# Second feed-forward: two accumulators for the scattered expert results, and a pass that joins them

## The chip, the cores and the metric

The kernel runs on one core of one Trainium2 chip. The metric is the device time of one execution in microseconds (us). Three runs of the kernel before gave a median of 1460.26 us (1459.17 to 1460.59). One more execution was taken with the profiler; all rows below are of that one.

## The reference

An audio tower of five parts over 16 items of 250 tokens and 256 features (4000 tokens): a cosine transform with a projection, an attention of 16 heads, a feed-forward with one of 8 experts per token, an attention with decay, and a feed-forward with 4 of 32 experts per token. Each part after the first adds to its input. The change lies in the last part, whose core is:

```python
logits = x @ gate_w.T
topk_w, topk_idx = jax.lax.top_k(softmax(logits), 4)
topk_w = topk_w / topk_w.sum(-1, keepdims=True)
...
gu = jnp.einsum('ech,ehi->eci', buf[:, :C], w_gate_up)          # C = 256 slots for each expert
expert_out = jnp.einsum('eci,eih->ech', silu_and_mul(gu), w_down)
routed = zeros_like(x).at[t_s].add(expert_out[e_s, slot] * gate)
return routed + silu_and_mul(x @ shared_w_gate_up) @ shared_w_down
```

A token is chosen by four experts, so its output row gets four additions from four different experts, besides the row that the shared expert and the stages before it make.

## The kernel before, in words

One program for the five engines, in four stages that follow one another: `stage_attention0`, `stage_ffn0`, `stage_attention1`, `stage_ffn1`. Each stage is one block in which every engine has its own list of instructions; semaphores order them, and at the end of a block all engines meet.

*First feed-forward (`stage_ffn0`).* Tokens are sorted by expert into tiles of 128 rows, and 39 tiles run through a ring of three buffers. SP (the queue that issues the plain DMAs) loads a tile (L1095) and stores a result (L1099). Between them it clears what a later stage needs: `xe`, the rows sorted for the second feed-forward, with 16 writes of 530 KB from a tile of zeros (L1106). Eleven of them stand in the loop over the tiles; after the loop come five more, then two writes of zeros to the last 256 rows of the output (L1121), and only then the loads and stores of the last six tiles. At the end SP waits for all of these.

*Second attention (`stage_attention1`).* POOL scatters every token's normalized row, with its weights, experts and number, into `xe` in DRAM (four scatters for each half of an item). At its start SP clears the semaphores of the last stage; at its end SP writes the 4000 rows of the output that hold everything but the routed experts (L1403).

*Second feed-forward (`stage_ffn1`).* 32 experts of 256 slots follow one another. For expert e:
- SP loads its 256 rows (L1879), its up weights (L1880) and its down weights (L1882) into a ring of four buffers (`RING`). The load of e waits until TensorE has done the down product of e-4.
- TensorE turns the rows (`turn`, L1899), makes gate and up products (`up`, L1909) and the down product (`down`, L1917). Its order is turn e+4, up e+3, down e+2.
- ScalarE copies the turned rows out of PSUM (L1946) and applies silu (L1952).
- VectorE works out weight and destination row of each slot (`weigh`, L1981 to L1990; empty slots get a row of the 256 behind the tokens), multiplies gate and up (`product`, L1996), and multiplies the down product by the weights into `yo` (`result`, L2004). Its order is weigh e+1, product e+1, result e.
- POOL adds the 256 rows of `yo` to the rows of the output in DRAM with two indirect DMAs of 128 rows with `compute_op=ALU.add` (`scatter`, L2041), after a tiny instruction on a scrap tile that serves as a marker (L2039).

Two scatters may meet in the same output row, as a token is in four experts, so they are kept one after the other: the scatter of e waits until the scatter of e-1 has landed. The semaphore `added[0]` counts the landings of even experts, `added[1]` those of odd ones:

```python
pool.wait_ge(y_set, e + 1)
if r % 2:
    pool.wait_ge(added[0], 8 * CT * (e + 1))
elif not (isinstance(e, int) and e == 0):
    pool.wait_ge(added[1], 8 * CT * e)
```

`yo` has two buffers, so `result` of e waits until the scatter of e-2 has landed (L2003). SP ends the program when all scatters have landed (L1890).

Of the kernel before, what the change touches and what calls it, by code (L numbers as in the profile page):

```python
# [4 lines left out]
F32 = mybir.dt.float32  # L5
# [4 lines left out]
ALU = mybir.AluOpType  # L10
# [19 lines left out]
ROW = D + 2 * TOPK + 1  # L30
OUTROWS = 1 + B * N + CAP1
I1 = 128

# [89 lines left out]
def stage_attention0(nc, g, x, w):  # L123

    ctx = ExitStack()
    with ctx:
# [563 lines left out]
        def _(pool):  # L690
# [48 lines left out]
            for b in range(B - 2, B + 1):  # L739
                body(Step(b // 2, b % 2))  # L740
def stage_ffn0(nc, g, w, xs, ys, xe, out):

    ctx = ExitStack()
    with ctx:  # L744
# [335 lines left out]
        def _(sp):  # L1080
# [37 lines left out]
            for n in range(TILES0 // RING - 2, FILLS):  # L1118
                clear(n)
            for t in range(CAP1 // 128):  # L1120
                sp.dma_start(out[OUTROWS - 128 * (t + 1):OUTROWS - 128 * t, :], zero[:, 0:D]).then_inc(cleared, 16)  # L1121
# [4 lines left out]
            for r in range(RING):  # L1126
                sp.wait_ge(y_out[r], 16 * (TILES0 // RING))
            sp.wait_ge(cleared, 16 * (FILLS + CAP1 // 128))

# [690 lines left out]
FFN1_SEMS = """x_in0 x_in1  # L1820
x_in2 x_in3 w_in0 w_in1 w_in2 w_in3 added0 added1
t_full t_out gu_full gs_set a_set dn_full y_set
weighing weighed placed marked zeroed base_out dumps_set"""


def stage_ffn1(nc, g, w, xe, out):


    ctx = ExitStack()
    with ctx:  # L1830
        def sb(name, shape, dt=F32):
            return ctx.enter_context(nc.sbuf_tensor("d_" + name, shape, dt))
# [19 lines left out]
        xT = sb("xT", [128, 2, DC, CAP])  # L1852
        yo = sb("yo", [128, 2, CT, D])
        hit = sb("hit", [128, 2, CT, K])
# [9 lines left out]
        w_in = sems("w_in0 w_in1 w_in2 w_in3")  # L1864
        added = sems("added0 added1")
        t_full, t_out, gu_full, gs_set, a_set, dn_full, y_set = sems("t_full t_out gu_full gs_set a_set dn_full y_set")
# [5 lines left out]
        def _(sp):  # L1872
# [13 lines left out]
            with sp.Fori(1, E // RING) as i:  # L1886
                for r in range(RING):
                    load(RING * i + r, r)
            for r in range(2):
                sp.wait_ge(added[r], 16 * CT * E // 2)  # L1890

# [76 lines left out]
        def _(dve):  # L1968
# [4 lines left out]
            def weigh(e, r, i):  # L1973
# [12 lines left out]
                dve.tensor_tensor(part[:, p, :, :], hit[:, p, :, :], tag[:, :, 0:K], ALU.mult).then_inc(weighing, 1)  # L1986
                dve.wait_ge(weighing, 3 * e + 2)
                dve.tensor_tensor(dest[:, r, :], free[:, p, :], tag[:, :, 2 * K], ALU.add).then_inc(placed, 1)
                dve.wait_ge(weighing, 3 * e + 3)
# [7 lines left out]

            def result(e, r):
                dve.wait_ge(dn_full, e + 1)
                dve.wait_ge(weighed, e + 1)  # L2000
                dve.wait_ge(placed, e + 1)
                if not (isinstance(e, int) and e < 2):
                    dve.wait_ge(added[r % 2], 8 * CT * (e - r % 2))  # L2003
                dve.tensor_tensor(yo[:, r % 2, :, :], pdn[r % 2][:, :].rearrange("p (t d) -> p t d", t=CT),  # L2004
                                  gate[:, r, :].unsqueeze(2).broadcast_to([128, CT, D]), ALU.mult).then_inc(y_set, 1)
# [5 lines left out]
            def steps(i):  # L2011
                for r in range(RING):
                    e, r1 = RING * i + r, (r + 1) % RING
                    last = isinstance(e, int) and e == E - 1
                    if not last:
                        weigh(e + 1, r1, i + (r + 1) // RING)
                        product(e + 1, r1)
                    result(e, r)

            steps(0)  # L2020
            with dve.Fori(1, E // RING - 1) as i:
                steps(i)
            steps(E // RING - 1)

        @block.gpsimd
        def _(pool):
# [3 lines left out]

            def scatter(e, r):

                pool.wait_ge(y_set, e + 1)
                if r % 2:
                    pool.wait_ge(added[0], 8 * CT * (e + 1))  # L2035
                elif not (isinstance(e, int) and e == 0):
                    pool.wait_ge(added[1], 8 * CT * e)
                wait_for(pool, marked, e)
                pool.tensor_tensor(scrap[0:1, 4:5], scrap[0:1, 0:1], scrap[0:1, 1:2], ALU.add).then_inc(marked, 1)  # L2039
                for t in range(CT):  # L2040
                    pool.indirect_dma_start(out[:, :], bass.IndirectOffsetOnAxis(ap=dest[:, r, t:t + 1], axis=0),  # L2041
                                            yo[:, r % 2, t, :], None, bounds_check=OUTROWS - 1, oob_is_err=True,
                                            compute_op=ALU.add).then_inc(added[r % 2], 16)

            for e in range(RING):
                scatter(e, e)
            with pool.Fori(1, E // RING) as i:  # L2047
                for r in range(RING):
                    scatter(RING * i + r, r)

# [9 lines left out]
def audio_tower(nc, x, w, out):  # L2060
    ctx = ExitStack()
    with ctx:
# [11 lines left out]
        g.attention1_in = g.sem("attention1_in")  # L2074
        xe = nc.dram_tensor("xe", (E1 * CAP1, ROW), F32, kind="Internal").ap()
        xs = nc.dram_tensor("xs", (E0 * XROWS, D), F32, kind="Internal").ap()
        ys = nc.dram_tensor("ys", (128 * TILES0, D), F32, kind="Internal").ap()
# [7 lines left out]
        g.dcst = sb("dcst", [HT, C_END2])  # L2085
        stage_ffn0(nc, g, w, xs, ys, xe, out)
        stage_attention1(nc, g, w, ys, xe, out)
        stage_ffn1(nc, g, w, xe, out)

# [56 lines left out]
```

## Time and profile before

| | us |
|---|---|
| median of three runs | 1460.26 |
| the profiled execution | 1463.06 |
| its span in the trace | 1461.2 |
| busy in the span: PE / DVE / ACT / POOL | 1161.8 / 786.0 / 657.5 / 903.5 |

The span runs from the first to the last thing that the profiler recorded; the 1.9 us between it and the profiled execution's time lie around it. The last stage begins with the loads at 1210 us and takes the last sixth of the span. In the rows that follow, PE is TensorE's matmul, PEld its weight load, DVE VectorE, ACT ScalarE, SPq the queue of SP. A row of a timeline gives start and length in us, the engine, the line, what is written <- what is read, and in brackets how long the engine was idle before and what released it.

### The profile page before, as it was taken

The page shows a single profiled execution, that of the slowest core. Times are in us where ns is not written, and L with a number is a line of the kernel's source. Part 1 is how long each engine was busy: PE and PEld are TensorE (multiplying, and loading weights), DVE is VectorE, ACT ScalarE, POOL GpSimd, SP SyncE. Part 2 cuts the span into 40 slices and gives each one's busy share as a digit, 9 for nine tenths or more (in the row PEclk, how much of TensorE's full clock was granted, in tenths as well). Part 3 has the DMA queues.
Part 4 walks back from the last instruction along what each step waited for, and adds up shares of the span by engine and source line. Part 5 has one row for each costly group of instructions (what it writes and reads, how often), then busy time and mean ns, then how long its engine had stood idle before and what let it go on. Part 6 is the DMA issues. An engine that isn't in the chain of part 4 may idle for free. (4 is left out here: it accounts for less than half of the span.)

```text
span 1461.2 us, 26247 instructions
## 1 busy us (share of the span) xinstructions
PE 1161.8 (80%) x7200; PEld 915.4 (63%) x7201; DVE 786.0 (54%) x3499; ACT 657.5 (45%) x1872; POOL 903.5 (62%) x923
## 2 busy tenths in 40 slices
PE   5689999999999999867749967888878596565651
PEld 3367777777777777646636656777767485454440
DVE  2577777777777777637833314666665542222221
ACT  2177777777777777741113324544445211111110
POOL 0498889998999999826710004778877621444444
PEclk9799999999999999995569988999998798888885
DMA  3100000000000000016234441222210025665653
GB/s 126 55 16 15 15 16 14 14 14 14 14 15 19 23 0 1 1 37 222 57 97 157 168 163 38 59 78 77 62 31 8 3 87 171 138 130 124 131 108 37
DMA packets 87669, 93.29 MB, mean 64 GB/s; under 512 B 25755, under 2 KB 77525, under 8 KB 87356
## 3 DMA queue, kind: packets, MB, share of 16 engines
q1 hardware_dynamic: 53820, 67.09, 14.2%
q0 software_dynamic: 33792, 25.52, 9.6%
q8 instruction: 26, 0.43, 0.1%
q14 instruction: 31, 0.25, 0.1%
HBM read 51.96 MB, written 48.65 MB: 69 GB/s over the span
## 5 line engine op out<-in xcount | busy, mean ns | idle before, releaser
L472 ACT ACTIVATE pr<-sm,nmax 125x125 f32<-125x125 f32 (+1 forms) x512 | 224.6, 443 | 3.9 <-DVE nmax L616 3.7
L712 POOL TENSOR_TENSOR pr<-pr,rinv 125x250 f32<-125x250 f32 (+1 forms) x256 | 203.1, 815 | 16.7 <-DVE rinv L623 16.7
L700 POOL TENSOR_TENSOR rot<-rot,cst 128x500 f32<-128x500 f32 x128 | 150.4, 1175 | 71.2 <-DVE rot L634 69.4
L1796 POOL DMA_INDIRECT xe<-c_xr,c_rowi x128 | 154.8, 1210 | 39.0 <-issue 38.0
L616 DVE CUSTOM_DVE_ANT_0 sm<-Sp,cst 125x125 f32<-125x125 f32 (+1 forms) x512 | 150.0, 349 | 46.7 <-issue 46.7
L479 ACT COPY prT<-PT 125x750 f32<-125x750 f32 x128 | 100.7, 787 | 128.7 <-PE PT L340 128.7
L340 PEld LDWEIGHTS PT<-cst,pr 125*125 125x125 f32 x768 | 93.3, 188 | 52.3 <-issue 50.7
L340 PE MATMUL PT<-cst,pr 125*125 125x125 f32 x768 | 116.6, 288 | 9.9 <-POOL pr L712 9.6
L331 PE MATMUL Sp<-kT,qT 64*125 64x125 f32 (+1 forms) x1024 | 117.0, 347 | 0.2 <-DVE nmax L616 0.2
L2041 POOL DMA_INDIRECT out_dram<-d_yo,d_dest x64 | 99.2, 1549 | 27.6 <-issue 27.6
L2004 DVE TENSOR_TENSOR d_yo<-d_pdn,d_gate 128x512 f32<-128x512 f32 x32 | 22.1, 691 | 165.3 <-DMA out_dram<-d_yo,d_dest 165.2
L1917 PE MATMUL d_pdn<-d_wdn,d_a 128*128 128x256 f32 x128 | 48.5, 516 | 78.4 <-DVE d_a L1996 78.4
L369 PE MATMUL Pj<-wo,oT 128*125 128x256 f32 x768 | 102.7, 283 | 1.4 <-DVE oT L601 1.4
L369 PEld LDWEIGHTS Pj<-wo,oT 128*125 128x125 f32 x768 | 99.0, 188 | 5.7 <-DVE oT L601 1.6
L472 ACT ACTIVATION_READ_ACCUMULATOR pr<-sm,nmax 125x1 f32 x512 | 97.2, 190 | 0.0
L353 PE MATMUL O<-prT,v 125*64 125x250 f32 x512 | 82.4, 399 | 13.3 <-DVE oT L601 11.1
L634 DVE STREAM_SHUFFLE rot<-gen 128x500 f32<-128x500 f32 x128 | 92.6, 723 | 0.0
L1917 PEld LDWEIGHTS d_pdn<-d_wdn,d_a 128*128 128x128 f32 x128 | 28.7, 245 | 93.8 <-DVE d_a L1996 78.0
L319 PE MATMUL gen<-zA,wA 128*128 128x250 f32 x256 | 78.7, 330 | 7.7 <-DVE wB L595 7.4
L705 POOL TENSOR_TENSOR qT<-qT,rot 128x500 f32<-128x500 f32 x64 | 81.3, 1270 | 5.0
L1800 POOL MEMSET c_scrap<- 1x2 f32 x1 | 0.1, 90 | 134.8 <-POOLq L744 134.8
L705 POOL TENSOR_TENSOR kT<-kT,rot 128x500 f32<-128x500 f32 x64 | 80.0, 1250 | 5.0
(286 smaller groups left out, 2788.1 us busy)
## 6 DMA issues: line engine op xcount, KB each, us to landing
xe<-b_zero SPq DMA_DIRECT2D x16, 530.0 KB, 2.8
d_x<-xe SPq DMA_DIRECT2D x32, 265.0 KB, 3.4
d_wgu<-in_L_ffn_w_gate_up_dram SPq DMA_DIRECT2D x32, 256.0 KB, 3.7
xin<-in_x_dram SPq DMA_DIRECT2D x16, 500.0 KB, 3.4
b_xg<-xs SPq DMA_DIRECT2D x39, 128.0 KB, 2.0
ys<-b_yo SPq DMA_DIRECT2D x39, 128.0 KB, 1.7
b_w<-in_L_ffn_W_dram SPq DMA_DIRECT2D x16, 256.0 KB, 5.7
d_wdn<-in_L_ffn_w_down_dram SPq DMA_DIRECT2D x32, 128.0 KB, 4.0
```

The source lines that it names most:

```text
L331: mm = pe.matmul(S[0:HT, hd, at:at + HT * (it + 1)], qT[r, s.par, t, at:at + HT], kT[r, s.par, t, 0:HT * (it + 1)], start=True, stop=True)
L340: mm = pe.transpose(PT[0:HT, hd, HT * j:HT * j + HT], pr[:, t % 2, hd, HT * j:HT * j + HT], ident[0:HT, 0:HT])
L369: mm = pe.matmul(P[0:HT, D * it:D * it + D], oT[:, x_part, grp % 2, c, HT * it:HT * it + HT], wo[:, y_part, 2 * grp + c, :], start=(grp + ...
L472: e = act.activation(pr[:, t % 2, hd, c], sm[:, t % 2, hd, c], ACT.Exp, bias=nmax[:, t % 2, it, hd:hd + 1], scale=-1.0, accum_out=sums[:, ...
L479: act.copy(prT[:, :, :], PT[0:HT, :, 0:3 * HT]).then_inc(pt_out, 1)
L616: e = dve.tensor_tensor_reduce(sm[:, t % 2, hd, c], S[0:HT, hd, c], cst[0:HT, C_MASK + HT * (1 - it):C_MASK + N], -HD ** -0.5, 3e38, ALU.a ...
L634: dve.stream_shuffle(rot[:, k % 2, :], gen[bank][:, 0:2 * N], [(i + 16) % 32 for i in range(32)]).then_inc(emptied[bank], 1)
L700: pool.tensor_tensor(turned, turned, cst[:, C_SIN:C_SIN + N].unsqueeze(1).broadcast_to([128, 2, N]), ALU.mult).then_inc(rot_set, 1)
L705: pool.tensor_tensor(to, to, turned, ALU.add).then_inc(roped, 1)
L712: e = pool.tensor_tensor(part, part, rinv[:, t % 2, :, it:it + 1].broadcast_to([HT, 2, HT * (it + 1)]), ALU.mult)
L1796: pool.indirect_dma_start(xe[:, :], bass.IndirectOffsetOnAxis(ap=rowi[:, par, it, c:c + 1], axis=0), xr[:, par, it, :], None, bounds_check ...
L2041: pool.indirect_dma_start(out[:, :], bass.IndirectOffsetOnAxis(ap=dest[:, r, t:t + 1], axis=0), yo[:, r % 2, t, :], None, bounds_check=OUT ...
```

## The change

Even experts still add into the output; odd ones add into `acc`, a second array of 4608 rows in DRAM, which is cleared in the first feed-forward by nine more writes of 512 KB in SP's queue. The scatter of e now waits for the landing of e-2, the last one that wrote the same array. `yo` gets four buffers, with one semaphore for each of the four places of the ring. `result` no longer waits for a landing; instead `weigh` of e+1 waits for the scatter of e-3, which read the `dest` that it is about to write. When all scatters have landed, SP and VectorE join the two arrays: 4096 rows in eight chunks of 512 rows, each loaded from both arrays (4 KB runs, 512 KB per load), added by VectorE and stored to the output, with buffers for four chunks; a chunk from the fifth on is loaded only after the store that empties its buffer has landed.

```diff
@@ -29,6 +29,8 @@
 ZROWS = 4
 ROW = D + 2 * TOPK + 1
 OUTROWS = 1 + B * N + CAP1
+ACCROWS = 4608
+JOINED = 128 * 32
 I1 = 128
 
 
...
@@ -1117,6 +1119,9 @@
                 clear(i)
             for n in range(TILES0 // RING - 2, FILLS):
                 clear(n)
+            for n in range(ACCROWS // 512):
+                sp.dma_start(acc[512 * n:512 * n + 512, :].rearrange("(p a) d -> p (a d)", a=4),
+                             zero[:, 0:4 * D]).then_inc(cleared, 16)
             for t in range(CAP1 // 128):
                 sp.dma_start(out[OUTROWS - 128 * (t + 1):OUTROWS - 128 * t, :], zero[:, 0:D]).then_inc(cleared, 16)
             for s in range(TILES0 - 2 * RING, TILES0):
@@ -1125,7 +1130,7 @@
                 store(s, s % RING)
             for r in range(RING):
                 sp.wait_ge(y_out[r], 16 * (TILES0 // RING))
-            sp.wait_ge(cleared, 16 * (FILLS + CAP1 // 128))
+            sp.wait_ge(cleared, 16 * (FILLS + ACCROWS // 512 + CAP1 // 128))
 
         @block.tensor
         def _(pe):
@@ -1818,12 +1823,13 @@
             for par in range(2):
                 pool.wait_ge(scattered[par], 16 * 2 * K * (B // 2))
 FFN1_SEMS = """x_in0 x_in1
-x_in2 x_in3 w_in0 w_in1 w_in2 w_in3 added0 added1
+x_in2 x_in3 w_in0 w_in1 w_in2 w_in3 added0 added1 added2 added3
+even_in0 even_in1 even_in2 even_in3 odd_in0 odd_in1 odd_in2 odd_in3 joined stored
 t_full t_out gu_full gs_set a_set dn_full y_set
 weighing weighed placed marked zeroed base_out dumps_set"""
 
 
-def stage_ffn1(nc, g, w, xe, out):
+def stage_ffn1(nc, g, w, xe, acc, out):
 
 
     ctx = ExitStack()
@@ -1850,7 +1856,11 @@
         wgu = sb("wgu", [128, RING, DC, 2 * I1])
         wdn = sb("wdn", [I1, RING, D])
         xT = sb("xT", [128, 2, DC, CAP])
-        yo = sb("yo", [128, 2, CT, D])
+        yo = sb("yo", [128, RING, CT, D])
+        CHUNKS, HELD = 8, 4
+        WIDE = JOINED // 128 // CHUNKS * D
+        even = sb("even", [128, HELD, WIDE])
+        odd = sb("odd", [128, HELD, WIDE])
         hit = sb("hit", [128, 2, CT, K])
         part = sb("part", [128, 2, CT, K])
         dump = sb("dump", [128, CT])
@@ -1862,7 +1872,9 @@
 
         x_in = sems("x_in0 x_in1 x_in2 x_in3")
         w_in = sems("w_in0 w_in1 w_in2 w_in3")
-        added = sems("added0 added1")
+        added = sems("added0 added1 added2 added3")
+        even_in, odd_in = sems("even_in0 even_in1 even_in2 even_in3"), sems("odd_in0 odd_in1 odd_in2 odd_in3")
+        joined, stored = sems("joined stored")
         t_full, t_out, gu_full, gs_set, a_set, dn_full, y_set = sems("t_full t_out gu_full gs_set a_set dn_full y_set")
         weighing, weighed, placed = sems("weighing weighed placed")
         marked, zeroed, base_out, dumps_set = sems("marked zeroed base_out dumps_set")
@@ -1886,8 +1898,28 @@
             with sp.Fori(1, E // RING) as i:
                 for r in range(RING):
                     load(RING * i + r, r)
-            for r in range(2):
-                sp.wait_ge(added[r], 16 * CT * E // 2)
+            for r in range(RING):
+                sp.wait_ge(added[r], 16 * CT * E // RING)
+
+            def chunk(rows, c):
+                return rows[1:1 + JOINED, :].rearrange("(p a) d -> p a d", p=128)[:, 4 * c:4 * c + 4, :]
+
+            def wide(buf, c):
+                return buf[:, c % HELD, :].rearrange("p (a d) -> p a d", a=4)
+
+            def store(c):
+                sp.wait_ge(joined, c + 1)
+                sp.dma_start(chunk(out, c), wide(even, c)).then_inc(stored, 16)
+
+            for c in range(CHUNKS):
+                if c >= HELD:
+                    store(c - HELD)
+                    sp.wait_ge(stored, 16 * (c - HELD + 1))
+                sp.dma_start(wide(even, c), chunk(out, c)).then_inc(even_in[c % HELD], 16)
+                sp.dma_start(wide(odd, c), chunk(acc, c)).then_inc(odd_in[c % HELD], 16)
+            for c in range(CHUNKS - HELD, CHUNKS):
+                store(c)
+            sp.wait_ge(stored, 16 * CHUNKS)
 
         @block.tensor
         def _(pe):
@@ -1985,6 +2017,8 @@
                 dve.wait_ge(weighing, 3 * e + 1)
                 dve.tensor_tensor(part[:, p, :, :], hit[:, p, :, :], tag[:, :, 0:K], ALU.mult).then_inc(weighing, 1)
                 dve.wait_ge(weighing, 3 * e + 2)
+                if not (isinstance(i, int) and i == 0):
+                    dve.wait_ge(added[r], 16 * CT * i)
                 dve.tensor_tensor(dest[:, r, :], free[:, p, :], tag[:, :, 2 * K], ALU.add).then_inc(placed, 1)
                 dve.wait_ge(weighing, 3 * e + 3)
                 dve.tensor_reduce(gate[:, r, :], part[:, p, :, :], AX.X, ALU.add).then_inc(weighed, 1)
@@ -1995,13 +2029,11 @@
                     dve.wait_ge(dn_full, e - 1)
                 dve.tensor_tensor(a[:, r % 2, :], pgu[r % 2][:, CAP:2 * CAP], gs[:, r % 2, :], ALU.mult).then_inc(a_set, 1)
 
-            def result(e, r):
+            def result(e, r, i):
                 dve.wait_ge(dn_full, e + 1)
                 dve.wait_ge(weighed, e + 1)
                 dve.wait_ge(placed, e + 1)
-                if not (isinstance(e, int) and e < 2):
-                    dve.wait_ge(added[r % 2], 8 * CT * (e - r % 2))
-                dve.tensor_tensor(yo[:, r % 2, :, :], pdn[r % 2][:, :].rearrange("p (t d) -> p t d", t=CT),
+                dve.tensor_tensor(yo[:, r, :, :], pdn[r % 2][:, :].rearrange("p (t d) -> p t d", t=CT),
                                   gate[:, r, :].unsqueeze(2).broadcast_to([128, CT, D]), ALU.mult).then_inc(y_set, 1)
 
             dve.wait_ge(dumps_set, CT)
@@ -2015,12 +2047,17 @@
                     if not last:
                         weigh(e + 1, r1, i + (r + 1) // RING)
                         product(e + 1, r1)
-                    result(e, r)
+                    result(e, r, i)
 
             steps(0)
             with dve.Fori(1, E // RING - 1) as i:
                 steps(i)
             steps(E // RING - 1)
+            for c in range(CHUNKS):
+                dve.wait_ge(even_in[c % HELD], 16 * (c // HELD) + 16)
+                dve.wait_ge(odd_in[c % HELD], 16 * (c // HELD) + 16)
+                dve.tensor_tensor(even[:, c % HELD, :], even[:, c % HELD, :], odd[:, c % HELD, :],
+                                  ALU.add).then_inc(joined, 1)
 
         @block.gpsimd
         def _(pool):
@@ -2028,25 +2065,26 @@
             pool.wait_ge(zeroed, 1)
             pool.wait_ge(base_out, 16 * B)
 
-            def scatter(e, r):
-
+            def scatter(e, r, i):
+
+                into = acc if r % 2 else out
                 pool.wait_ge(y_set, e + 1)
-                if r % 2:
-                    pool.wait_ge(added[0], 8 * CT * (e + 1))
-                elif not (isinstance(e, int) and e == 0):
-                    pool.wait_ge(added[1], 8 * CT * e)
+                if r >= 2:
+                    pool.wait_ge(added[r - 2], 16 * CT * (i + 1))
+                elif not (isinstance(i, int) and i == 0):
+                    pool.wait_ge(added[r + 2], 16 * CT * i)
                 wait_for(pool, marked, e)
                 pool.tensor_tensor(scrap[0:1, 4:5], scrap[0:1, 0:1], scrap[0:1, 1:2], ALU.add).then_inc(marked, 1)
                 for t in range(CT):
-                    pool.indirect_dma_start(out[:, :], bass.IndirectOffsetOnAxis(ap=dest[:, r, t:t + 1], axis=0),
-                                            yo[:, r % 2, t, :], None, bounds_check=OUTROWS - 1, oob_is_err=True,
-                                            compute_op=ALU.add).then_inc(added[r % 2], 16)
+                    pool.indirect_dma_start(into[:, :], bass.IndirectOffsetOnAxis(ap=dest[:, r, t:t + 1], axis=0),
+                                            yo[:, r, t, :], None, bounds_check=OUTROWS - 1, oob_is_err=True,
+                                            compute_op=ALU.add).then_inc(added[r], 16)
 
             for e in range(RING):
-                scatter(e, e)
+                scatter(e, e, 0)
             with pool.Fori(1, E // RING) as i:
                 for r in range(RING):
-                    scatter(RING * i + r, r)
+                    scatter(RING * i + r, r, i)
 
 class Shared:
     pass
@@ -2073,6 +2111,7 @@
         g.back = sb("back", [HT, NT], U32)
         g.attention1_in = g.sem("attention1_in")
         xe = nc.dram_tensor("xe", (E1 * CAP1, ROW), F32, kind="Internal").ap()
+        acc = nc.dram_tensor("acc", (ACCROWS, D), F32, kind="Internal").ap()
         xs = nc.dram_tensor("xs", (E0 * XROWS, D), F32, kind="Internal").ap()
         ys = nc.dram_tensor("ys", (128 * TILES0, D), F32, kind="Internal").ap()
         stage_attention0(nc, g, x, w)
...
```

## Rows read from the trace of the kernel before

**Rows 1.** Waits from 1225 to 1461 us: who waited, for whom, us in total, times, longest.

```profile
DVE d_yo L2004 <- DMA out_dram<-d_yo,d_dest: 165.2, 30, 6.9
```

**Rows 2.** Instructions by line, 1225 to 1461 us: count, busy, mean ns, idle before.

```profile
L2041 POOL DMA_INDIRECT out_dram<-d_yo,d_dest x64 | 99.2, 1549 | 27.6 <-issue 27.6
L2004 DVE TENSOR_TENSOR d_yo<-d_pdn,d_gate 128x512 f32<-128x512 f32 x32 | 22.1, 691 | 165.3 <-DMA out_dram<-d_yo,d_dest 165.2
L1996 DVE TENSOR_TENSOR d_a<-d_pgu,d_gs 128x256 f32<-128x256 f32 x31 | 13.2, 424 | 5.6 <-ACT d_gs L1952 5.2
L2039 POOL TENSOR_TENSOR d_scrap<-d_scrap 1x1 f32<-1x1 f32 x32 | 5.9, 184 | 113.1 <-DMA out_dram<-d_yo,d_dest 59.3 <-issue 36.0 <-DVE d_yo L2004 17.7
```

**Rows 3.** Timeline of POOL, 1205 to 1462 us: start, length, instruction, [idle before].

```profile
1228.17 0.22 POOL L2039 TENSOR_TENSOR d_scrap<-d_scrap 1x1 f32<-1x1 f32 x1 [17.70 <-DVE d_yo L2004]
...
1237.33 0.18 POOL L2039 TENSOR_TENSOR d_scrap<-d_scrap 1x1 f32<-1x1 f32 x1 [4.87 <-issue]
...
1339.76 0.18 POOL L2039 TENSOR_TENSOR d_scrap<-d_scrap 1x1 f32<-1x1 f32 x1 [2.27 <-DMA out_dram<-d_yo,d_dest]
1340.47 1.55 POOL L2041 DMA_INDIRECT out_dram<-d_yo,d_dest  x1 [0.53 <-issue]
...
1347.59 0.18 POOL L2039 TENSOR_TENSOR d_scrap<-d_scrap 1x1 f32<-1x1 f32 x1 [3.72 <-DMA out_dram<-d_yo,d_dest]
...
1452.04 0.18 POOL L2039 TENSOR_TENSOR d_scrap<-d_scrap 1x1 f32<-1x1 f32 x1 [2.26 <-DMA out_dram<-d_yo,d_dest]
...
1454.61 1.54 POOL L2041 DMA_INDIRECT out_dram<-d_yo,d_dest  x1 [0.30 <-issue]
```

**Rows 4.** DMA queues, 1226 to 1425 us: packets, MB, share of 16 engines.

```profile
q1 hardware_dynamic: 19264, 18.61, 31.0%
q0 software_dynamic: 7769, 7.08, 29.5%
```

**Rows 5.** Windows: length, busy PE, PEld, DVE, ACT, POOL, PEclk, DMA share, GB/s.

```profile
850.00:855.00 5.00, 2.19 (x10) 1.17 (x8) 1.18 (x3) 1.47 (x4) 0.00 (x0) 1.00 1.02 395
1240.00:1250.00 10.00, 7.59 (x37) 5.75 (x35) 1.60 (x7) 2.28 (x6) 4.72 (x4) 1.00 0.82 194
1250.00:1300.00 50.00, 31.14 (x112) 24.20 (x112) 11.32 (x49) 6.47 (x14) 22.97 (x21) 0.80 0.61 126
```

**Rows 6.** Timeline of POOL around 1010 us, in the second attention.

```profile
1009.79 1.30 POOL L1780 DMA_INDIRECT c_yg<-ys,c_idx  x1 [0.30 <-issue]
1011.12 0.18 POOL L1809 TENSOR_TENSOR c_scrap<-c_scrap 1x1 f32<-1x1 f32 x1
```

**Rows 7.** Timeline of TensorE at 1236 to 1239 us and at 1349 us.

```profile
1236.12 1.89 PE L1909 MATMUL d_pgu<-d_xT,d_wgu 128*128 128x256 f32 x8
1237.85 1.03 PE L1917 MATMUL d_pdn<-d_wdn,d_a 128*128 128x256 f32 x4
1238.71 0.60 PE L1899 MATMUL d_pT<-cst,d_x 128*128 128x128 f32 x4
...
1349.31 2.08 PE L1917 MATMUL d_pdn<-d_wdn,d_a 128*128 128x256 f32 x4 [4.56 <-DVE d_a L1996]
```

**Rows 8.** DMA issues of the whole run: count, KB each, median us to landing.

```profile
xe<-b_zero SPq DMA_DIRECT2D x16, 530.0 KB, 2.8
d_x<-xe SPq DMA_DIRECT2D x32, 265.0 KB, 3.4
xin<-in_x_dram SPq DMA_DIRECT2D x16, 500.0 KB, 3.4
```

**Rows 9.** Timeline of SP and TensorE, 840 to 880 us, first feed-forward.

```profile
846.28 5.50 SPq L1106 DMA_DIRECT2D xe<-b_zero  x6
851.83 2.54 SPq L1121 DMA_DIRECT2D out_dram<-b_zero  x2
855.74 0.35 SPq L1095 DMA_DIRECT2D b_xg<-xs  x1
...
857.80 0.69 PE L1141 MATMUL b_pxT<-cst,b_xg 128*128 128x128 f32 x2 [5.50 <-DMA b_xg<-xs]
```

More of the change, by code:

```diff
@@ L740, in _, with stage_ffn0 @@
                 body(Step(b // 2, b % 2))
-def stage_ffn0(nc, g, w, xs, ys, xe, out):
+def stage_ffn0(nc, g, w, xs, ys, xe, acc, out):
     ctx = ExitStack()
@@ L2085, in audio_tower @@
         g.dcst = sb("dcst", [HT, C_END2])
-        stage_ffn0(nc, g, w, xs, ys, xe, out)
+        stage_ffn0(nc, g, w, xs, ys, xe, acc, out)
         stage_attention1(nc, g, w, ys, xe, out)
-        stage_ffn1(nc, g, w, xe, out)
+        stage_ffn1(nc, g, w, xe, acc, out)
 _INS = ["x", "L0_tok_W", "L0_tok_b", "L0_tok_alpha", "L0_attn_w_q", "L0_attn_w_kv", "L0_attn_w_out",
```

## Prediction

> **What bounds the kernel now.** I read the waits of the last stage first, then its instructions by line, then POOL's timeline, because the change touches the second feed-forward, which runs from 1210 us to the end. The waits say that VectorE stood 165.2 us at L2004, waiting for scatters into the output to land [rows 1]. By line, POOL's two scatters per expert (64 at 1549 ns) are 99.2 us of work, and the marker at L2039 was preceded by 113.1 us of idle time, of which 17.7 us is the wait for the first result [rows 2]. The other 95.4 us over 31 intervals is 3.08 us per expert: the wait of expert e for the scatter of expert e-1 to land. POOL's timeline shows a cycle: marker 0.18, gap 0.53, scatter 1.55, gap 0.30, scatter 1.55, together 4.11 us [rows 2, 3, 6], then the wait, 2.27 us at its shorter and 3.72 to 4.87 us at its longer [rows 3]. The first marker starts at 1228.17, the 32nd at 1452.04: 223.9 us in 31 intervals, 7.22 us each. 4.11 + 3.08 makes 7.19, so POOL's work and the landing account for the whole stage. VectorE's 165.2 us waits for the same landings and is not a second cost. TensorE needs 0.60 + 1.89 + 1.03 = 3.5 us per expert at 2.4 GHz [rows 7] and is not the bound.
>
> **Part 1: two accumulators.** The wait for the previous expert goes; e now waits for e-2. What is late next has four candidates, per expert:
> - POOL's own work. A POOL instruction that waits for nothing follows a scatter after 0.03 us [rows 6], so 4.11 + 0.03 = 4.14 us.
> - The chain through one accumulator. Two periods must hold one POOL cycle and one landing wait L: (4.14 + L)/2. L of 3.72 gives 3.9 us, L of 4.87 gives 4.5 us [rows 3].
> - The 16 DMA engines. From 1226 to 1425 us (199 us) the scatters' queue took 29.5% and the loads' queue 31.0% [rows 4]; 27 experts were scattered and 28 loaded there, so 2.17 + 2.20 = 4.38 us of all 16 engines per expert. The fullest 10 us of this stage that I cut has a DMA share of 0.82, the clears at 850 us reach 1.02 [rows 5]: 4.38/0.82 = 5.3 us, 4.38/1.02 = 4.3 us.
> - The loads. The load of e+4 waits for the down product of e, lands after 3.4 us [rows 8], and turn, up and down follow: about 0.25 + 3.4 + 3.5 for two experts, 3.6 us each.
>
> Three of the four lie between 4.1 and 4.5 us, and work that shares so closely rarely reaches its floor. I take the DMA engines at a share of 0.93, about midway between 0.82 and 1.02: **4.7 us**. The last five scatters have no loads beside them and are taken at 4.14. So 26 x 4.7 + 5 x 4.14 = 142.9 us instead of 223.9: **-81 us**. Bounds: 31 x 4.14 = 128.3 (-95.5 us) and 26 x 5.34 + 20.7 = 159.5 (-64 us).
>
> The new wait stands in VectorE's weigh, for the scatter of e-3 ahead of expert e+1's rows. Queued behind it are the product of e+1 (0.42 us) and the result of e (0.69 us) [rows 2], and TensorE's down product waits for the first, POOL for the second. At 4.7 us the scatter of e-3 has landed 14.1 - 4.14 - 4.87 = 5.1 us before POOL is due for e: cover for the small work behind it. The four result buffers serve the same distance and cost nothing. TensorE's clock is cover too: from 1240 to 1250 us, 7.59 of 10 us busy, it had 2.4 GHz; from 1250 to 1300 us, 31.14 of 50 busy, the mean is 0.80 [rows 5], and at 1349 us, after a wait of 4.56 us, the same down product takes 2.08 instead of 1.03 us [rows 7]. At 4.7 us it would wait about 1.2 us per expert, so I expect the upper level; at the lower one an expert would cost it 7 us and the gain of that stretch would be gone.
>
> **Part 2: the pass that joins.** It starts when the last scatter has landed, where the kernel now ends, so all of it is on the path. Eight chunks move 524 KB three times: 12.6 MB. At the 395 GB/s of the clears, which also move 4 KB runs, with little else running [rows 5], one such transfer takes 1.33 us and all take 32 us. SP's order adds bubbles. Alone, 500 KB in the same form land after 3.4 us and a 530 KB write after 2.8 us [rows 8]. Eight loads: 3.4 + 7 x 1.33 = 12.7 us, store 0 behind them: 14.0. Then SP waits for each store to land before it loads the next chunk into its buffer: 3.4 + 1.33 + 1.33 (the next store queues behind the loads) = 6.1 us, three times: 32.3. The last loads land 4.7 us later (37.0), and behind them are four stores of 1.33: 42.3. The additions (128x1024; by the rows of 256 and 512 elements 0.69 + 2 x 0.27 = 1.2 us [rows 2]) lie beside transfers. With the last landing **+43 us**. Bounds: bytes and one landing, 35 us; nothing overlapped, 8 x (4.7 + 1.2 + 2.8) = 70 us.
>
> The Trainium skill, in "DMA: Bandwidth & Descriptors", section "Specifications", puts the HBM limit of a core at about 358 GB/s, which speaks for a longer pass: an estimate of 35 instead of 32 us for the bytes. The 395 GB/s in the clears' window disagree.
>
> **Part 3: clearing the second accumulator.** Nine writes of 512 KB are put into SP's queue of the first feed-forward, behind the clears of xe and ahead of the last tiles' loads and stores. Eight writes there already keep SP from 846.28 to 855.74 us, and TensorE stood 5.50 us until the next tile came [rows 9]. So nothing hides more: 4.72 MB / 395 GB/s = **+12 us**. Bounds: SP's pace at the six clears (5.50/6 = 0.92 us each [rows 9]) gives 8 us; the pace of the whole burst, 3.52 MB in 9.46 us, gives 13 us. Twelve more semaphores to clear on SP at the start of the second attention delay only two weight loads that are used after it: 0.
>
> **Sum.** -81 + 43 + 12 = -26 us. The profiled execution took 1463.06 us, 1461.2 of it span; it would take 1437. The median of the runs is 2.8 us lower, so I predict 1434 us. About 0.2% (3 us) is what a measurement can tell from no change.
>
> **Rivals.**
> - *POOL is the bound.* If the DMA engines give both queues what they need, the period is 4.14 us: -95.5 + 55 = -40, 1420 us. For it: the share passes 1.0 elsewhere [rows 5]. Against: DMA work per expert is more than 4.14 us.
> - *The DMA engines stay at 0.82.* Period 5.34 us: -64 + 55 = -9, 1451 us. For it: no 10 us cut of this stage is fuller. Against: in those 10 us the scatters waited for each other, so the share was not asked to rise.
> - *Slower: the landing grows.* Every scatter now meets loads and the other accumulator's scatter on the same engines. The chain (4.14 + L)/2 costs the 55 us that parts 2 and 3 add when the period is 5.70 us, that is from L = 7.3 us on. With L = 9 us the period is 6.6 us: 26 x 6.57 + 20.7 = 191.5, -32 + 55 = +23, 1483 us. For it: L rises from 2.27 to 3.72 and 4.87 us, as far as loads run beside it [rows 3]. Against: it would have to be half as long again as the longest of these.
> - *The change does not do what it says.* If scatters still followed one another (one queue generates all), the period stays 7.22 and the kernel pays 55 us: 1515 us. Against: on POOL a scatter is issued 0.30 us after the one before without waiting for its landing [rows 3, 6].
>
> On the third: the Trainium skill, same page, "Latency and other measured facts", gives HBM access 0.2 us on average and 2 us at high load and calls this most of a DMA's fixed cost. An estimate by it, 1.8 us on top of 4.87, is a period of 5.4 us and about 1452 us. No row here shows so long a wait.
>
> **Chances.** Forecast 0.45, POOL the bound 0.20, engines at 0.82 0.18, landing grows 0.14, no independence 0.03. The first two and most of the third are faster; the third with a long pass ends at no change or slower. Faster 0.81, within 0.2% 0.04, slower 0.15. The two lowest bounds together with 8 us give 1408, the three highest 1479; for 8 in 10 I take 1413 to 1458, which holds the first three cases.
>
> **What would show it.** Right: POOL's markers 4.5 to 5.0 us apart with waits under 1 us; VectorE without the wait at the result; a DMA share near 0.9 in the stage; about 43 us of loads and stores after the last scatter, with SP waiting for stores; TensorE idle some 17 us instead of 5.5 at the tile behind the clears. Wrong: markers over 5.7 us apart, a granted clock at the lower level through the stage, or a pass of 60 us.

## The result and the profile after

| | before | after |
|---|---|---|
| median, us | 1460.42 | 1415.53 (1411.21 to 1417.62) |
| profiled execution / its span, us | 1463.06 / 1461.2 | 1417.62 / 1415.8 |
| first marker to last, us | 223.87 | 125.67 |
| last marker to end of span, us | 9.16 | 54.52 |
| first marker at, us | 1228.17 | 1235.61 |

The ratio of after to before is 0.9687, 95% interval 0.9666 to 0.9708: 45 us faster, where 26 were forecast and the range reached from 2 to 47. The three last rows of the table make the span's difference: -98.2 + 45.4 + 7.4 = -45.4 us.

POOL's timeline of the kernel after (start, length, instruction, idle before) answers to [rows 3]:

```profile
1235.61 0.22 POOL L2077 TENSOR_TENSOR d_scrap<-d_scrap 1x1 f32<-1x1 f32 x1 [17.27 <-DVE d_yo L2036]
...
1285.42 0.18 POOL L2077 TENSOR_TENSOR d_scrap<-d_scrap 1x1 f32<-1x1 f32 x1 [0.34 <-DMA out_dram<-d_yo,d_dest]
1286.14 1.55 POOL L2079 DMA_INDIRECT out_dram<-d_yo,d_dest  x1 [0.54 <-issue]
1288.00 1.54 POOL L2079 DMA_INDIRECT out_dram<-d_yo,d_dest  x1 [0.30 <-DMA acc<-d_yo,d_dest]
1289.02 0.58 POOL L2077 TENSOR_TENSOR d_scrap<-d_scrap 1x1 f32<-1x1 f32 x1
...
1353.87 0.58 POOL L2077 TENSOR_TENSOR d_scrap<-d_scrap 1x1 f32<-1x1 f32 x1
...
1357.57 0.59 POOL L2077 TENSOR_TENSOR d_scrap<-d_scrap 1x1 f32<-1x1 f32 x1
...
1361.28 0.58 POOL L2077 TENSOR_TENSOR d_scrap<-d_scrap 1x1 f32<-1x1 f32 x1
...
1363.97 1.54 POOL L2079 DMA_INDIRECT acc<-d_yo,d_dest  x1 [0.30 <-issue]
```

The marker no longer stands behind 2.3 to 4.9 us of idle time; most rows have no bracket at all. 125.67 us in 31 intervals are 4.05 us each, and the last three intervals, with no loads beside them, are 3.70 us. Look at where the marker stands: at 1289.02 it starts 1.02 us after the second scatter's start at 1288.00, while that scatter's record still runs (it ends at 1289.54), and takes 0.58 instead of 0.18 us. It ends 0.06 us after the scatter's record, and where the next scatter's row in [rows 3] stands behind a gap of 0.53 us, such a marker is followed by one of 0.24 us.

The waits of the same stage (who, for whom, us in total, times, longest), which answer to [rows 1]:

```profile
DVE d_dest L2022 <- DMA acc<-d_yo,d_dest: 19.3, 13, 3.2
DVE d_dest L2022 <- DMA out_dram<-d_yo,d_dest: 16.6, 11, 2.1
POOL d_scrap L2077 <- issue: 2.3, 4, 1.0
POOL d_scrap L2077 <- DMA out_dram<-d_yo,d_dest: 1.3, 4, 0.5
```

VectorE's wait moved from the result to the destination rows in weigh and shrank from 165.2 to 35.9 us; POOL's idle time in front of a marker is 3.6 us in all, where it was 95.4.

Windows of two loaded stretches and one of the joining pass (columns as in [rows 5]):

```profile
1240.00:1290.00 50.00, 41.40 (x198) 33.03 (x196) 20.05 (x85) 12.00 (x25) 38.83 (x37) 0.97 1.01 225
1290.00:1340.00 50.00, 41.68 (x194) 33.84 (x192) 19.87 (x85) 11.62 (x24) 39.40 (x37) 0.93 1.01 228
1385.00:1395.00 10.00, 0.00 (x0) 0.00 (x0) 1.23 (x1) 0.00 (x0) 0.00 (x0) 0.50 0.79 254
```

The DMA share in the loaded stretches is 1.01, where the kernel before had 0.61; TensorE is at the upper clock level nearly throughout (0.97 and 0.93). In the pass the share is 0.79.

DMA issues from 1233 to 1338 us (count, KB, median us from issue to landing):

```profile
d_x<-xe SPq DMA_DIRECT2D x26, 265.0 KB, 4.3
out_dram<-d_yo,d_dest POOLq DMA_INDIRECT x26, 5.2
acc<-d_yo,d_dest POOLq DMA_INDIRECT x24, 5.7
```

A scatter now lands 5.2 to 5.7 us after its issue, a load of rows 4.3 us; [rows 8] has 3.4 for the load.

SP's timeline from the last scatter on:

```profile
1368.23 0.35 SPq L1918 DMA_DIRECT2D d_even<-out_dram  x1
...
1374.46 0.35 SPq L1912 DMA_DIRECT2D out_dram<-d_even  x1
1382.55 0.33 SPq L1918 DMA_DIRECT2D d_even<-out_dram  x1
...
1383.40 0.43 SPq L1912 DMA_DIRECT2D out_dram<-d_even  x1
1389.64 0.33 SPq L1918 DMA_DIRECT2D d_even<-out_dram  x1
...
1404.53 6.84 SPq L1912 DMA_DIRECT2D out_dram<-d_even  x4
```

and SP's waits in it:

```profile
SPq L1918 <- DMA out_dram<-d_even: 25.0, 4, 7.7
```

The pass begins at 1368.23. Each of the four later chunks is loaded only when a store has landed: the loads of chunks four to seven come 7.0 to 7.1 us apart, and SP stood 25.0 us for those four stores. From last marker to the end it is 54.52 us instead of 9.16: the pass costs 45.4 us.

SP and TensorE around the clears, which answer to [rows 9]:

```profile
846.23 5.49 SPq L1108 DMA_DIRECT2D xe<-b_zero  x6
851.76 11.53 SPq L1123 DMA_DIRECT2D acc<-b_zero  x9
863.33 2.52 SPq L1126 DMA_DIRECT2D out_dram<-b_zero  x2
867.26 0.35 SPq L1097 DMA_DIRECT2D b_xg<-xs  x1
...
869.35 0.69 PE L1146 MATMUL b_pxT<-cst,b_xg 128*128 128x128 f32 x2 [17.09 <-DMA b_xg<-xs]
```

Nine clears take SP 11.53 us; the load behind them starts 21.03 us after the burst began (9.46 before), and TensorE stood 17.09 us instead of 5.50. That is 11.6 us. The first marker of the last stage is only 7.4 us later, because the second attention, whose code is the same, took 4.2 us less in this execution (338.0 before, 333.8 here, from SP's first load of that stage to POOL's first instruction of the next).

### The profile page after: what moved, and what is told of

It is laid out like the page before. It is cut to its first block and busy times, and to the rows that moved or that the text cites. A ratio compares the mean times of both kernels' runs of the same rounds, so it can differ in the third digit from the quotient of the medians.

```text
span 1415.8 us, 26300 instructions
## 1 busy us (share of the span) xinstructions
PE 1130.5 (80%) x7200; PEld 894.8 (63%) x7201; DVE 796.8 (56%) x3507; ACT 656.9 (46%) x1872; POOL 901.4 (64%) x923
## 5 line engine op out<-in xcount | busy, mean ns | idle before, releaser
L333 PEld LDWEIGHTS Sp<-kT,qT 64*125 64x125 f32 x1024 | 66.3, 185 | 22.4 <-issue 22.4
L322 PE MATMUL gen<-zB,wB 128*128 128x250 f32 x256 | 66.9, 284 | 0.0
L1941 PE MATMUL d_pgu<-d_xT,d_wgu 128*128 128x256 f32 x256 | 66.5, 407 | 0.0
L321 PEld LDWEIGHTS gen<-zA,wA 128*128 128x128 f32 x256 | 50.0, 195 | 12.5 <-issue 5.5
```

What stands on the lines that cost most here:

```text
L321: pe.matmul(g[:, N * a:N * a + N], wA[:, col:col + 128], zA[:, par, :], start=True, stop=False)
L333: mm = pe.matmul(S[0:HT, hd, at:at + HT * (it + 1)], qT[r, s.par, t, at:at + HT], kT[r, s.par, t, 0:HT * (it + 1)], start=True, stop=True)
L1941: mm = pe.matmul(pgu[r % 2][:, CAP * n:CAP * n + CAP], wgu[:, r, c, I1 * n:I1 * n + I1], xT[:, r % 2, c, :], start=(c == 0), stop=(c == DC ...
```

## The experiments

Each kernel was timed beside the kernel before on its own chip; medians of the kernel before lay between 1457.5 and 1463.1 us there, so ratios are what is compared across sets.

**One chain again.** The scatter of e waits for e-1, all else as changed:

```diff
-                if r >= 2:
-                    pool.wait_ge(added[r - 2], 16 * CT * (i + 1))
+                if r >= 1:
+                    pool.wait_ge(added[r - 1], 16 * CT * (i + 1))
                 elif not (isinstance(i, int) and i == 0):
-                    pool.wait_ge(added[r + 2], 16 * CT * i)
+                    pool.wait_ge(added[RING - 1], 16 * CT * i)
```

> The changed kernel with one edit: the scatter of e waits for the landing of e-1 again, though they add into different arrays. Two arrays, four buffers, clears and the joining pass stay. Theory (the wait for the landing before was the cost, and two arrays are what allows to drop it): POOL's markers go from 4.05 back to about 7.2 us apart, 31 x 3.15 = +98 us, about 1513 us. Rival (the gain comes from the four buffers and from VectorE no longer waiting at the result): the markers stay near 4 us apart, about 1416 us.

Measured: 1529.71 us, ratio 1.0472 (1.0428 to 1.0515); markers 7.74 us apart. The theory holds: the wait for the scatter before was the cost. But the interval is 0.5 us longer than in the kernel before, which the next experiment shows alone.

**Four buffers alone.** The kernel before with `yo` of four buffers and the wait in weigh, one array, no clears, no pass (from the changed kernel: `into = out`, the waits of the diff above, clears and pass taken out).

> The kernel before with only the four result buffers, their four semaphores and the wait moved from the result to weigh: all scatters go into the output, the scatter of e waits for e-1, no second array, no clears of it, no joining pass. Theory: VectorE's 165 us of waiting was beside POOL's wait, so the time stays that of the kernel before, 1460 us within 3. Rival (VectorE's wait was on the path): up to 98 us less, 1362 us.

Measured: 1479.62 us, ratio 1.0116 (1.0079 to 1.0154). Both theories fell: it is 17 us *slower*, with markers 7.82 us apart instead of 7.22. The cause must lie in the landing, as POOL's own work is the same. The timelines of the kernel before, of SP's load of rows and POOL's second scatter and next marker:

```profile
1297.95 1.54 POOL L2041 DMA_INDIRECT out_dram<-d_yo,d_dest  x1 [0.30 <-issue]
1298.39 0.37 SPq L1879 DMA_DIRECT2D d_x<-xe  x1
...
1303.76 0.18 POOL L2039 TENSOR_TENSOR d_scrap<-d_scrap 1x1 f32<-1x1 f32 x1 [4.27 <-issue]
...
1306.34 1.54 POOL L2041 DMA_INDIRECT out_dram<-d_yo,d_dest  x1 [0.31 <-issue]
1307.81 0.37 SPq L1879 DMA_DIRECT2D d_x<-xe  x1
...
1310.41 0.18 POOL L2039 TENSOR_TENSOR d_scrap<-d_scrap 1x1 f32<-1x1 f32 x1 [2.53 <-DMA out_dram<-d_yo,d_dest]
```

and of the kernel with four buffers:

```profile
1294.36 1.54 POOL L2062 DMA_INDIRECT out_dram<-d_yo,d_dest  x1 [0.30 <-issue]
1294.48 0.37 SPq L1888 DMA_DIRECT2D d_x<-xe  x1
...
1300.65 0.18 POOL L2060 TENSOR_TENSOR d_scrap<-d_scrap 1x1 f32<-1x1 f32 x1 [4.74 <-DMA out_dram<-d_yo,d_dest]
...
1303.22 1.54 POOL L2062 DMA_INDIRECT out_dram<-d_yo,d_dest  x1 [0.30 <-issue]
1303.69 0.37 SPq L1888 DMA_DIRECT2D d_x<-xe  x1
...
1308.95 0.18 POOL L2060 TENSOR_TENSOR d_scrap<-d_scrap 1x1 f32<-1x1 f32 x1 [4.19 <-issue]
```

Before, once the loop has settled, every other load is issued 0.4 to 0.5 us after a second scatter, and POOL then stands idle 3.5 to 4.3 us (4.27 above); the loads between are issued 1.3 to 1.5 us after it, and POOL stands idle 2.3 to 2.6 us (2.53 above). With four buffers nearly every load comes within 0.6 us of a second scatter, ahead of it or behind it, and the waits are 3.2 to 4.7 us. The last intervals of both kernels, which have no loads beside them, show waits of 2.2 to 2.4 us. So with VectorE's wait at the result every other load fell where it cost the landing little, and without it none does. The last experiment but one tests this. Each load of rows has two weight loads 0.6 and 1.1 us behind it; the three were not told apart.

**No joining pass.** Loads of the chunks, additions and stores taken out; the odd experts' sums never reach the output.

> The changed kernel without the joining pass: it leaves out the loads of the eight chunks, the additions and the stores, so the odd experts' sums never reach the output. Theory: the whole pass is on the path, from the first load at 1368.2 us to about 1413 us: -45 us, about 1371 us. Rival (the end of the program or the landing of the last scatter would have taken part of that time anyway): less than 40 us, above 1376 us.

Measured: 1369.33 us, ratio 0.9361 (0.9324 to 0.9398); last marker to end of span 9.43 us. The pass is wholly on the path, 45 us.

**The clears alone.** The kernel before with the nine clears in SP's queue:

```diff
+            for n in range(ACCROWS // 512):
+                sp.dma_start(acc[512 * n:512 * n + 512, :].rearrange("(p a) d -> p (a d)", a=4),
+                             zero[:, 0:4 * D]).then_inc(cleared, 16)
```

> The kernel before with only the nine clears of a second array, which nothing reads. Theory: +12 us on SP's queue, of which nothing is hidden: 1472 us, and the second attention takes the same time as in the kernel before. Rival (the second attention, which took 4 us less behind the longer pause in the changed kernel's trace, gains that by the pause): 1468 us, and TensorE or POOL shorter in the second attention.

Measured: 1472.50 us, ratio 1.0067 (1.0041 to 1.0092), 6 to 13 us. SP's row of the clears in its timeline:

```profile
846.57 11.37 SPq L1122 DMA_DIRECT2D acc<-b_zero  x9
```

From the start of the burst to the next load it is 20.89 us, against 9.46 without; it is 20.9 to 21.1 in all eight kernels that have the clears there. The second attention took 336.7 us, and between 330.2 and 336.7 in those eight, 334.4 to 338.3 in the five without: part of that lies between executions of one code. Whether the longer pause gives anything back stays open; the medians of the two groups differ by 1.4 us.

**The clears early.** A tile of zeros is set by POOL in the first attention, and SP writes the second array behind that stage's last weight loads:

```diff
+            sp.wait_ge(zero0_set, 1)
+            for n in range(ACCROWS // 512):
+                sp.dma_start(acc[512 * n:512 * n + 512, :].rearrange("(p a) d -> p (a d)", a=4),
+                             zero0[:, :]).then_inc(cleared0, 16)
```

> The changed kernel with the nine clears moved to SP's queue of the first attention, behind the last weight loads, from a tile of zeros that POOL sets there. Theory: they find idle DMA engines and an idle SP, so the 12 us at the end of the first feed-forward go: 1404 us. Rival 1 (the second attention loses the 4 us that it took less in the changed kernel's trace): 1408 us. Rival 2 (the clears delay the first attention's loads of x): 1412 us or more.

Measured: 1402.81 us, ratio 0.9592 (0.9568 to 0.9616). The theory holds: the clears cost their 12 us only because of their place.

**Fewer loads, more loads.** What sets 4.05 us? First without the weight loads of experts 4 to 31 (they are computed with the first four experts' weights), then with 256 KB more per expert:

```diff
+                if not first:
+                    return
                 sp.dma_start(wgu[:, r, :, :], ...
```

> The changed kernel without the weight loads of experts 4 to 31, which are computed with the weights of experts 0 to 3: 384 KB less per expert, the rows of x are still loaded. Theory (with loads beside them the scatters are held by the DMA engines, 4.09 us per expert, against 3.70 in the last three intervals, where POOL alone sets the pace): the markers come 3.7 to 3.8 us apart throughout, about -10 us, 1406 us. Rival (POOL sets the pace throughout): 4.05 us as before, 1416 us.

Measured: 1403.39 us, ratio 0.9602 (0.9574 to 0.9630), markers 3.72 us apart from first to last.

```diff
+                if not first:
+                    sp.wait_ge(extra[r], 16 * i)
+                sp.dma_start(more[:, r, :, :], w["L1_ffn_w_gate_up"][bass.ds(e, 1), :, :].rearrange(
+                    "e (c p) i -> p (e c) i", p=128)).then_inc(extra[r], 16)
```

> The changed kernel with one more load of 256 KB per expert into a tile that nothing reads. Theory (DMA engines full): 0.65 to 0.9 us more per expert in 28 intervals, +18 to +25 us, 1434 to 1441 us, with a DMA share that stays at about 1.0. Rival (POOL sets the pace and the DMA engines have room): 1416 us, with a share above 1.1.

Measured: 1416.61 us, ratio 0.9688 (0.9662 to 0.9714), the changed kernel's own; markers 4.11 us apart. A window of the kernel with fewer loads (columns as in [rows 5]):

```profile
1240.00:1290.00 50.00, 46.70 (x233) 37.58 (x231) 22.34 (x98) 13.97 (x29) 42.45 (x42) 1.00 0.89 151
```

and its scatters' landings from 1240 to 1345 us (count, median us from issue to landing):

```profile
acc<-d_yo,d_dest POOLq DMA_INDIRECT x29, 4.0
out_dram<-d_yo,d_dest POOLq DMA_INDIRECT x28, 3.9
```

The same window of the kernel with more loads:

```profile
1240.00:1290.00 50.00, 40.16 (x199) 32.13 (x198) 18.66 (x82) 11.65 (x26) 38.38 (x37) 1.00 1.12 292
```

and its scatters' landings:

```profile
out_dram<-d_yo,d_dest POOLq DMA_INDIRECT x26, 5.8
acc<-d_yo,d_dest POOLq DMA_INDIRECT x26, 5.7
```

The two runs contradict the theory of full engines: fewer loads help, more do not hurt, and the share goes from 1.01 to 1.12 with 30% more bytes per us. What the interval follows is the landing: 3.9 to 4.0 us from issue with fewer loads, 5.2 to 5.7 in the changed kernel, 5.7 to 5.8 with more. From a marker to its second scatter's start it is 2.58 us (1285.42 to 1288.00 above). Two intervals must hold that and one landing: (2.58 + 5.2)/2 = 3.9 and (2.58 + 5.7)/2 = 4.1 us, as measured; with (2.58 + 4.0)/2 = 3.3 us the landing is early enough, and POOL's own 3.7 us is left.

The changed kernel's trace bears this out. A marker can be late without any idle time of POOL, as it could start 1.02 us after the second scatter's start and that scatter's record lasts 1.54 us. From the third expert on, 19 of the 30 markers start more than 1.1 us after that start. Sixteen of them start 0.07 to 0.13 us after the landing of e-2 was counted and are late by 11.2 us together; the other three start 0.23 to 0.25 us after VectorE's result and are late by 1.6 us. This new theory has its own test:

**Four arrays.** Each place of the ring has its own array, so a scatter waits for e-4 alone; the third and fourth are neither cleared nor joined, which leaves half of the sums out.

```diff
-                into = acc if r % 2 else out
+                into = (out, acc, acc2, acc3)[r]
...
+                if not (isinstance(i, int) and i == 0):
+                    pool.wait_ge(added[r], 16 * CT * i)
```

> The changed kernel with a third and a fourth array, one for each place of the ring, so that a scatter waits for e-4 alone. The two more arrays are neither cleared nor joined, so the sums of half of the experts are left out; loads, clears of the second array and the joining pass stay. Theory (in the changed kernel the interval is set by the landing of e-2 where that comes later than POOL's own cycle allows; the DMA engines are not the bound): markers at POOL's own pace of 3.71 us with all loads in place, 31 x 0.34 = -10.5 us, 1405 us. Rival (loads and scatters fill the engines and set the pace): no change, 1416 us, landings later still.

Measured: markers 3.81 us apart; 1410.07 us, ratio 0.9682 (0.9657 to 0.9708). Two windows of its loaded stretch:

```profile
1240.00:1290.00 50.00, 41.21 (x206) 33.59 (x207) 20.00 (x86) 12.43 (x26) 41.26 (x39) 1.00 1.05 237
1290.00:1340.00 50.00, 42.87 (x216) 34.48 (x215) 22.31 (x93) 12.74 (x27) 41.93 (x40) 1.00 1.07 246
```

and the landings in `acc`, `acc2` and `acc3`, which the view puts together:

```profile
acc<-d_yo,d_dest POOLq DMA_INDIRECT x42, 5.1
```

From first marker to the pass's first load it is 125.0 us instead of 132.6: 7.6 us of the 10.5. The engines are fuller (1.05 and 1.07) and the landings hardly shorter, so the wait for e-2 had set the pace, and the engines were not the bound. How much it cost is less sure. Four other kernels with the changed kernel's scatters and loads (the one without the pass, the one with early clears, the one with eight chunks and the one with both of these) show 3.94 to 4.05 us between markers, so the gain is 0.1 to 0.25 us per interval. The time doesn't show it: the ratio is 0.9682 beside the changed kernel's 0.9687, which by their intervals leaves room for some 5 us, not for 10, and the profiled execution was the fastest of its six.

The remaining 0.1 us over POOL's pace is not a landing. From the fifth expert on, ten markers are late by the same measure, by 4.0 us together, and all ten start 0.09 to 0.23 us after the end of VectorE's result. One of them, behind VectorE's product of the next expert:

```profile
1279.00 0.42 DVE L2030 TENSOR_TENSOR d_a<-d_pgu,d_gs 128x256 f32<-128x256 f32 x1 [2.96 <-ACT d_gs L1984]
...
1280.29 0.18 POOL L2075 TENSOR_TENSOR d_scrap<-d_scrap 1x1 f32<-1x1 f32 x1 [0.48 <-DVE d_yo L2036]
```

The product had waited 2.96 us for ScalarE's silu, and the result (1279.37 to 1280.06) stands behind it in VectorE's order.

**Eight chunks held.** Buffers for all chunks of the pass (`CHUNKS, HELD = 8, 8`).

> The changed kernel with buffers for all eight chunks of the joining pass, so that no load waits for a store. Theory (SP's waits for stores to land are 25 us of the pass, and the engines pause in them): the bytes alone are left, 24 transfers of 1.25 to 1.33 us and one first landing of 3.4, 34 to 36 us instead of 45: -10 us, 1406 us. Rival (the engines are the bound of the pass anyway): no change, 1416 us.

Measured: 1398.39 us, ratio 0.9573 (0.9542 to 0.9604); last marker to end 40.10 us instead of 54.52. The pass from its third load on:

```profile
1364.00:1394.00 30.00, 0.00 (x0) 0.00 (x0) 9.80 (x8) 0.00 (x0) 0.00 (x0) 0.50 1.02 403
```

With no load waiting for a store the engines move 403 GB/s throughout: 12.6 MB in 31 us. SP's waits were 14.4 us of the pass.

**Loads gated.** The kernel with four buffers and one array, and one wait more in SP's load:

```diff
                     sp.wait_ge(dn_full, e - RING + 1)
+                    sp.wait_ge(marked, e - RING + 1)
```

> The kernel with four result buffers and one array (scatter of e behind e-1), with one more wait: SP's load of an expert also waits for a POOL marker, so that it is issued when a scatter begins, about 2.6 us ahead of that expert's second scatter, and not within half a us of it. Theory (that kernel is 17 us slower than the one before because every load now meets the last part of a landing, where before only every other one did): waits for the landing of 2.3 to 2.6 us throughout, markers 6.4 to 6.6 us apart instead of 7.8, about -33 us, 1447 us, faster than the kernel before by some 16 us. Rival (more transfers in flight slow every landing, whenever they start): 1480 us as without the gate.

Measured: 1441.00 us, ratio 0.9886 (0.9859 to 0.9913); markers 6.70 us apart. POOL's marker, SP's load, the second scatter and the next marker:

```profile
1312.59 0.18 POOL L2061 TENSOR_TENSOR d_scrap<-d_scrap 1x1 f32<-1x1 f32 x1 [2.32 <-DMA out_dram<-d_yo,d_dest]
1313.02 0.37 SPq L1889 DMA_DIRECT2D d_x<-xe  x1
...
1315.16 1.54 POOL L2063 DMA_INDIRECT out_dram<-d_yo,d_dest  x1 [0.30 <-issue]
...
1319.30 0.18 POOL L2061 TENSOR_TENSOR d_scrap<-d_scrap 1x1 f32<-1x1 f32 x1 [2.59 <-issue]
```

Every load is now issued 2.1 us ahead of a second scatter, and all waits for a landing are 2.2 to 3.0 us. One wait more makes the kernel with four buffers 2.3% faster (34 us) and beats the kernel before by 1.1%, with one array. That loads issued near the second scatter cost its landing some 1.5 us is thereby shown; by what means is not.

**Both improvements.** Early clears and eight chunks held.

> The changed kernel with the clears moved to the first attention and buffers for all eight chunks of the joining pass. Theory: the two gains add, -12.5 and -17 us, 1386 us. Rival (one of the two was a difference between executions): 1392 us or more.

Measured: 1389.99 us, ratio 0.9539 (0.9513 to 0.9564), the fastest of all. The times do not show the full sum: by the ratios the two single changes gained 14 and 17 us on the changed kernel, and both together gained 22. The median lies between the theory's 1386 us and the rival's 1392; on the base of the changed kernel's own set the ratio makes 1393, so the rival is not ruled out. In the traces the two parts that were aimed at do add: the first marker is 11.8 us earlier than the changed kernel's, the end 14.5 us closer to the last marker. The single runs' traces had more than that, in stretches whose code is the same: from first to last marker they took 122.0 and 123.6 us, where the changed kernel took 125.7 and this one 125.5, and the kernel with eight chunks had a second attention of 330.2 us (333.8 in the changed kernel). So a part of the single gains seems to lie between executions; that was not tested.

## Why the prediction was right, and where it was not

- *What bounds the kernel* was right: with the wait for e-1 back, the interval goes back (7.74 us), without it, it is 4.05.
- *The interval after* is the step that missed: 4.7 us was taken, from 4.38 us of DMA work at a share of 0.93, and 4.05 was measured: -98 instead of -81 us, nearly all of the 19 us between forecast and result. The sign of markers 4.5 to 5.0 us apart did not come. Two parts of the step failed. The share is not a ceiling at about 1: it was 1.01 in the changed kernel and 1.12 with more loads. And POOL's floor of 4.14 us, the sum of its rows laid end to end, was too high: the next marker's record lies beside the second scatter's, the gap behind it is 0.24 us instead of 0.53, and 3.70 is the floor. ([rows 6], which gave 0.03 us between the two, is another case: a marker behind a gather of 1.30 us, not behind this scatter.) The candidate that was set aside, the chain through one accumulator, is the one that holds, in the lower half of its 3.9 to 4.5 us. By its time the result is the first rival's (1420 us), but the rival's reason, POOL as the bound throughout, held only in the last intervals, without loads.
- *The wait in weigh* was covered as reckoned: 36 us of VectorE's idle time, with three of POOL's markers late behind VectorE, by 1.6 us together. That *the four buffers cost nothing* has no test in the changed kernel, which was not run with two; with one array they cost 17 us, a change of the loads' times that the prediction did not look for.
- *TensorE's clock* stayed at the upper level nearly throughout, as expected (0.97 and 0.93 of it in the two stretches above).
- *The joining pass*, +43 us, measured 45.4; SP's steps were 7.0 us instead of 6.1.
- *The clears*, +12 us, measured 11.6 in the trace, nothing hidden.
- *Landing grows*, the slower rival: it did grow, to 5.2 to 5.7 us from issue, 3.7 to 4.2 from the second scatter's end, but stayed below the 7.3 us from which it decides. The estimate by the Trainium skill's "DMA: Bandwidth & Descriptors", section "Latency and other measured facts", 1.8 us more under high load, went further than the medians here. The HBM limit of about 358 GB/s in the section "Specifications" of the same page of the Trainium skill was passed again: 403 GB/s over 30 us of loads and stores.
- The second attention's 4.2 us belong to no step; they favoured the result by a tenth of it, which is luck.

## What to carry to other kernels

When a serial wait is removed, write down every candidate for what is late next with its own formula, and do not let a share of a shared resource outweigh a chain of dependences: here a DMA share of 1.01 still rose to 1.12 when more loads were added, and the chain through one accumulator set the pace. Cheap preparation of a new buffer is cheap only where nothing queues behind it: the same nine clears cost 12 us at the end of one stage and nothing that shows in an earlier one. And a wait that looks idle may be setting the times of transfers on another queue; before it is moved, look at what is issued in its rhythm.

## What the runs showed of the hardware that was not expected

- By the trace's records, a marker on POOL that waits for nothing starts about 1.0 us after the start of the accumulating scatter ahead of it, whose record lasts 1.54 us; in the kernel before every marker waited, so no row of that stage showed it.
- The landing of a scatter depends on when loads are issued against it. POOL's wait behind the second scatter was 2.2 to 2.4 us with no load beside it, 2.3 to 2.6 with the load of rows 1.3 to 1.5 us after that scatter's start, 2.2 to 3.0 with it 2.1 us ahead, and mostly 3.2 to 4.7 with it within 0.6 us.
- One core moved 403 GB/s over 30 us of mixed 4 KB loads and stores.
